# Reordering a fused layer: the u/z and C products on TensorE, fg's low part on VectorE, odd q_h casts on ScalarE

### What does this kernel compute?

```python
xn = _layernorm(x)                       # x: (16, 1024, 256)
# attention part: a linear recurrence along the tokens
pre = xn @ W_toP;  U = einsum('btd,dpa->btpa', xn, W_U);  Fg = sigmoid(xn @ W_F)
t = (U * W_V).sum(-1) + pre              # (b, t, 128)
lam = sigmoid(Fg @ W_lam);  u_in = t @ B_mat          # (b, t, 64)
s[t] = lam[t] * s[t-1] + u_in[t]
h = (t + s @ C_mat) @ W_fromP            # (b, t, 256)
# ffn part: ternary weights, squared relu, a low-rank term
g = bitlinear(xn, w_fc) + gate * (xn @ v.T @ fast_b.T @ u.T)   # hidden 1024
y = bitlinear(relu(g) ** 2, w_proj)
out = x + h + y
```

### Which lines change?

Six things move. On TensorE the u/z product goes from block 3 to block 2, ahead of `from_product`, and the C product goes from ahead of `project(i, 5)` in block 7 to behind it. fg's low part is taken by VectorE in place of GpSimd. On ScalarE the odd q_h casts become a second Square with q_h as output, straight behind the first; VectorE keeps the even ones. In VectorE's list z_low goes from block 4 to block 3, the moments from block 2 to block 4, and guess from block 4 to block 6. Semaphores follow.

```diff
             def relu(i, h):
                 act.wait_ge(p_ready, at(i, H, h + 1))
                 act.wait_ge(q_done, at(i, H, h - 1))
+                if h % 2:
+                    act.wait_ge(qh_odd_done, at(i, H // 2, h // 2))
...
                 act.activation(q_buf[:, h % QR, :], r_buf[:, h % 2, :], ACT.Square).then_inc(q_done, 1)
+                if h % 2:
+                    act.wait_ge(q_used, at(i, H, h + 1 - QR))
+                    act.activation(q_h[:, h % QR, :], r_buf[:, h % 2, :], ACT.Square).then_inc(qh_odd_done, 1)
...
+            def fg_low(i):                       # on VectorE; GpSimd's is gone
+                dve.wait_ge(fgh_done, at(i, 1, 1))
+                dve.wait_ge(decay_ready, at(i, 1, 0))
+                dve.tensor_tensor(fg_l[:, :], fg[:, :], fg_h[:, :], ALU.subtract).then_inc(fgl_done, 1)
...
             def split_q(i, h):
                 dve.wait_ge(q_done, at(i, H, h + 1))
                 dve.wait_ge(q_used, at(i, H, h + 1 - QR))
-                dve.tensor_copy(q_h[:, h % QR, :], q_buf[:, h % QR, :]).then_inc(qh_done, 1)
-                dve.wait_ge(qh_done, at(i, H, h + 1))
+                if h % 2:
+                    dve.wait_ge(qh_odd_done, at(i, H // 2, h // 2 + 1))
+                else:
+                    dve.tensor_copy(q_h[:, h % QR, :], q_buf[:, h % QR, :]).then_inc(qh_even_done, 1)
+                    dve.wait_ge(qh_even_done, at(i, H // 2, h // 2 + 1))
...
                     if h == 2 and not is_tile(i, 0):          # VectorE's tile_steps
                         y_scaled(i - 1)
-                    if h == 2 and two_more:
+                    if h == 3 and not last:
+                        fg_low(i + 1)
+                        z_low(i + 1, k + 1)
+                    if h == 4 and two_more:
                         moments(i + 2, k + 2)
-                    if h == 4 and two_more:
+                    if h == 6 and two_more:
                         guess(i + 2)
-                    if h == 4 and not last:
-                        z_low(i + 1, k + 1)
                     if h == 5 and not last:
                         decay_sum(i + 1)
...
                         if h == 2:                            # TensorE's tile_steps
                             gate_product(i + 1, k + 1)
-                        if h == 3:
                             uz_product(i + 1, k + 1)
...
-                        if h == 7:
-                            c_product(i + 1)
...
                     elif not first:
                         project(i - 1, h - LAG + H)
+                    if h == 7 and not last:
+                        c_product(i + 1)
```

More of the change, by code:

```diff
@@ L235, in build @@
         q_done = sem("q_done")
-        qh_done = sem("qh_done")
+        qh_even_done = sem("qh_even_done")
+        qh_odd_done = sem("qh_odd_done")
         ql_done = sem("ql_done")
@@ L369, in moments_of @@
                 assert steps[0] == POOL_STEPS
[L371 to L375, removed]
             pool.wait_ge(ident_ready, 3)
@@ L383, in _ @@
                 pool.tensor_tensor(lo, of, hi, ALU.subtract).then_inc(split_lo, 1)
-            fg_low(0)
             moments_of(1)
             def tile_steps(i, k):
-                if not is_tile(i, NT - 1):
-                    fg_low(i + 1)
                 if not (isinstance(i, int) and i + 2 >= NT):
@@ L691, in _ @@
             ins.then_inc(low_ready, 1)
+            fg_low(0)
             z_low(0, 0)
```

### What does the profiler show before the change?

One profiled execution on the slowest core, in us unless ns is written; L12 is line 12 of the kernel. 1 busy time (PEld: TensorE's weight loads), 2 busy tenths in 40 slices (PEclk: granted clock), 3 DMA queues, 4 the chain that ended last, 5 costly groups with the idle time before them and its releaser, 6 DMA issues.

```text
span 832.2 us, 15341 instructions
## 1 busy us (share of the span) xinstructions
PE 802.6 (96%) x4752; PEld 693.0 (83%) x4752; DVE 661.9 (80%) x1232; ACT 490.6 (59%) x808; POOL 244.4 (29%) x753
## 2 busy tenths in 40 slices
PE   2699999999999999999999999999999999999997
PEld 2588888888888888888888888888888888888876
DVE  4868878877887877888887788787788888788774
ACT  3555666565665556566566566555656655655663
POOL 4431223332223333222333322333322233332200
PEclk9989999999999999999999999999999999999999
DMA  8000111101111110111110111111011111011001
GB/s 268 2 1 1 52 51 51 52 3 51 52 51 50 50 30 20 50 50 50 50 50 12 39 50 50 50 50 38 12 50 50 50 50 50 21 31 51 26 26 52
DMA packets 37949, 37.41 MB, mean 45 GB/s; under 512 B 2704, under 2 KB 37280, under 8 KB 37920
## 3 DMA queue, kind: packets, MB, share of 16 engines
q1 hardware_dynamic: 36000, 36.51, 14.1%
q10 hardware_dynamic: 1920, 0.54, 0.4%
HBM read 20.27 MB, written 16.78 MB: 45 GB/s over the span
## 4 chain that ended last, share of the span: by engine, by line
PE 94%; DVE 2%; issue 2%; POOL 1%; ACT 0%; DMA 0%; DVEq 0%
PE bank L826 29%; PE bank L818 28%; PE bank L755 16%; PE bank L819 7%; PE bank L807 6%; PE bank L768 4%; PE bank L797 1%; PE bank L788 1%; PE bank L787 1%; PE bank L798 1%; DVE sign L659 0%; DVE xn L558 0%; PE bank L876 0%; DVE s_row_inv L713 0%; DVE y_sb L609 0%
## 5 line engine op out<-in xcount | busy, mean ns | idle before, releaser
L446 ACT ACTIVATE r_buf<-bank,s 128x512 f32<-128x512 f32 x256 | 176.4, 689 | 293.0 <-PE bank L819 293.0
L826 PE MATMUL bank<-tern,q_h 128*128 128x256 f32 x1024 | 254.6, 283 | 0.8 <-DVE q_l L603 0.8
L826 PE MATMUL bank<-tern,q_l 128*128 128x256 f32 x1024 | 250.8, 279 | 0.0
L601 DVE CAST q_h<-q_buf 128x512 fp32r<-128x512 f32 x256 | 130.3, 509 | 138.2 <-ACT q_buf L452 136.9
L818 PE MATMUL bank<-xT_h,tern 128*128 128x512 f32 x512 | 202.4, 395 | 0.5 <-ACT low_st L495 0.5
L818 PE MATMUL bank<-xT_l,tern 128*128 128x512 f32 x512 | 202.8, 396 | 0.0
L826 PEld LDWEIGHTS bank<-tern,q_h 128*128 128x128 f32 x1024 | 192.6, 188 | 9.8 <-DVE q_l L603 1.0
L826 PEld LDWEIGHTS bank<-tern,q_l 128*128 128x128 f32 x1024 | 192.5, 188 | 8.5
L603 DVE TENSOR_TENSOR q_l<-q_buf,q_h 128x512 fp32r<-128x512 f32 x256 | 179.2, 700 | 8.8
L375 POOL TENSOR_TENSOR fg_l<-fg,fg_h 128x512 fp32r<-128x512 f32 x32 | 41.6, 1301 | 457.0 <-ACT fg_h L426 457.0
L452 ACT ACTIVATE q_buf<-r_buf 128x512 f32<-128x512 f32 x256 | 161.3, 630 | 10.9
(11 more groups left out here) (136 smaller groups left out, 1170.9 us busy)
## 6 DMA issues: line engine op xcount, KB each, us to landing
xbuf<-L_attn_x SPq DMA_DIRECT2D x32, 512.0 KB, 4.5
out<-obuf SPq DMA_DIRECT2D x31, 512.0 KB, 3.2
wfc_nat<-L_ffn_w_fc SPq DMA_DIRECT2D x1, 1024.0 KB, 11.8
wpj_nat<-L_ffn_w_proj SPq DMA_DIRECT2D x1, 1024.0 KB, 9.2
wu_nat<-L_attn_W_U SPq DMA_DIRECT2D x1, 512.0 KB, 8.6
out<-obuf SPq DMA_DIRECT2D x2, 256.0 KB, 2.2
wv_all<-L_attn_W_V ACTq DMA_DIRECT2D x1, 256.0 KB, 5.4
wtop_nat<-L_attn_W_toP ACTq DMA_DIRECT2D x1, 128.0 KB, 6.6
```

Of the source, the lines that this page charges most:

```text
L446: act.activation(r_buf[:, h % 2, :], p_bank[h % 2][:, :], ACT.Relu, scale=s1[:, h:h + 1]).then_inc(r_done, 1)
L601: dve.tensor_copy(q_h[:, h % QR, :], q_buf[:, h % QR, :]).then_inc(qh_done, 1)
L826: ins = pe.matmul(dst, m[:, h % QR, c * P:(c + 1) * P], tern2[:, h, :], start=False, stop=(h == H - 1 and m is q_l), skip_group_check=True)
```

### What were the times without the change?

| what | before |
|---|---|
| time, median of 3 | 835.07 us (834.87 to 835.65) |
| profiled execution | 834.0 us, its span 832.2 us |
| busy: PE, DVE, ACT, POOL | 96%, 80%, 59%, 29% |
| granted TensorE clock | 0.993 of full speed |
| one tile: C product at 508.51 and again at 533.03 us | 24.52 us |
| start of hidden(i, h), h = 2, 3, 4, 5, 6, 7, 0 | 515.11, 520.19, 523.69, 526.26, 528.36, 531.86, 534.53 us |
| from one TensorE pass of 512 columns to the next; of 256 | 0.23 us; 0.12 us |
| ScalarE: relu, square, z_st (mean of one) | 0.69, 0.63, 0.59 us |
| VectorE: q_h cast, q_l (mean of one) | 0.51, 0.70 us |
| VectorE: scan, then the two parts of s_st, in that tile | 1.20, 0.42, 0.69 us |
| VectorE: four bn_stats (moments), four xn (norm), in that tile | 1.39, 1.38 us |
| GpSimd: fg_l | 1.30 us |
| GpSimd: a Newton step, start to start, VectorE idle; VectorE busy | 0.28; 0.72 us |

### Did it help?

The edit cost 12.3% of the run time.

The changed kernel took 938.16 us (936.32 to 938.42) beside 834.97 us for the kernel before, measured together: a ratio of 1.1231, 95% interval 1.1212 to 1.1251. It is slower by 103.2 us.

What follows compares the result with a forecast made beforehand. TensorE was taken to bound the kernel, held by the chain to the C product; waits of 1.4 + 2.2 = 3.6 us a tile, about 108 us in 30 tiles, less little for the removed waits, gave 943 us, range 903 to 968.

Steps and rivals of the forecast that it cites:

- TensorE streams but for two short waits a tile: Waits of about 0.3 us each at the C and W_fromP products; removing both gains at most 10 us in all.
- The C product has no slack: On TensorE: it starts when s_st's low part is done, near 535.2 us, but TensorE is ready at 533.8: 1.4 us a tile.
- guess comes late, its Newton steps hold norm: Twelve GpSimd steps, 0.28 to 0.72 us each, end near 537.5 to 538; TensorE's transposes of xn wait 2.2 us more.
- ScalarE's odd casts hold z_high and q_l(5): The new odd cast precedes z_st's high part, done 525.4 us, with VectorE idle before z_low; square(5)'s cast holds q_l(5) until 532.6.
- The sum, 3.6 us a tile in 30 tiles, 108 us: Waits at C product and transposes, 1.4 + 2.2 us a tile over a gapless 24.2 to 24.5, give 943 us.
- The strongest way to the other side: ScalarE's and VectorE's chains hold more slack than counted, so only the two removed waits show: 825 us; chance of faster 0.06.

### Why was the prediction right, and which step of it failed?

Predicted were 943 us and a range of 903 to 968; measured 938.16. The main cause of the slowdown is where VectorE's list now takes the moments and guess: with these two calls put back the changed kernel took 846.6 us instead of 938.2, and with VectorE's new order alone the kernel before went from 834.5 to 892.4 us.

- *TensorE streams but for two short waits a tile, worth at most 10 us.* Right. TensorE's two moves alone gave 826.6 us beside 834.6, and a tile went from 24.5 to 24.2 us.
- *The C product has no slack, and s_st, behind the moments, comes 1.4 us after TensorE is ready.* Right: the C product waited 1.31 to 1.40 us in the tiles from 400 to 607 us. The times on the way fit as well. Counted from the transposes (511.2 us in the tile that the forecast started from), z_low was forecast at 14.2 us, decay_sum at 18.2 and the end of s_st at 24.0; they came at 14.2, 18.1 and 23.9. With the moments in their old block the C product no longer waited at all.
- *guess comes late, its Newton steps hold norm, and the transposes wait 2.2 us more.* Right: they waited 2.1 to 2.4 us, and norm itself 1.0 to 1.3 us for GpSimd. With one Newton round instead of three norm did not wait for GpSimd and the time fell by 45 us to 893.0. The steps took 0.20 us beside VectorE's scan and up to 0.65 us beside its subtractions, and ended 4.6 us after guess (571.59 to 576.22 us), a little sooner than the forecast 4.8 to 5.3 us. The Trainium skill, page "SBUF — State Buffer", section "SBUF: two separate sides", says that VectorE and GpSimd hold a shared pair of ports as an exclusive lock, taken among others by a VectorE operation with two SBUF inputs. By that, a step beside q_l, which has two, waits for its end, and the trace agrees: 574.74 + 0.65 = 575.39 us, and q_l ended at 575.33.
- *ScalarE's odd casts hold z_high and q_l(5) and so lengthen the chain.* The waits came where they were forecast (5.43 us at z_low, 0.63 us at q_l), but as a cost this step failed: with all casts back on VectorE the kernel took 941.1 us. z_high then comes 0.6 us sooner, but the casts stand on VectorE in the same chain, and guess waits 0.37 us for the variance that GpSimd has not finished. Here the cast moved within the chain; it was not added to it.
- *The sum, 3.6 us a tile in 30 tiles, 108 us.* Mis-sized in two ways that nearly cancel. The waits are 3.5 us a tile over a gapless tile of 24.2, but a tile before took 24.5, so only 3.2 us are new, 95 us in 30 tiles. Against that stands a term that the prediction lacked: after the waits TensorE's granted clock fell to half in five tiles, 1.6 us each, 8 us. So the waits were forecast well, but that 943 lies within 5 us of the measured time is partly luck.
- *The strongest way to the other side: the chains hold more slack than counted, 825 us.* They hold none where it matters. VectorE idles for 5.4 us a tile, but ahead of z_low, where it can't be used by what stands behind in the list. TensorE's moves alone do come near that time (826.6 us).

Why the parts together cost more than apart: VectorE's order cost 57.8 us on the old order of TensorE, but its moments and guess alone cost 91.5 us with the rest of the change present. TensorE's moves, which made the kernel before 8 us faster, work against VectorE's new order: with the u/z product in block 2, hidden(3) comes later, and with it relu(3), z_high and all that hangs on z_low. Two kernels with VectorE's new order and all casts on VectorE, which differ by TensorE's order and by the engine of fg's low part, show it: relu(3) came 10.4 us after the transposes in the one and 11.6 in the other, guess 20.2 and 21.4, and a tile took 26.5 and 27.7 us, the whole 892.4 and 941.1. The 1.2 us make 36 us in 30 tiles, and seven tiles drawn out by the clock make 11 of the other 13. With VectorE's old order the same late relu(3) cost nothing: in the kernel with TensorE's moves alone it came 11.6 us after the transposes as well, and a tile took 24.2 us.

With moments and guess back the changed kernel was still 20 us slower than with TensorE's moves alone (846.6 and 826.6), 0.67 us a tile, and the transposes waited 0.9 us instead of 0.2 to 0.3. Most of this arises ahead of decay_sum, which came 16.8 us after the transposes instead of 16.3. Whether it is z_low's place ahead of q_l(3) or the odd cast ahead of z_high was not tried.

### What carries over to other kernels?

In a list that an engine runs in order, work without a waiting reader (moments) goes where the engine stands still, not between a late input and the result that TensorE waits for. Before a short instruction is moved back, count what it starts on another engine: guess takes 0.17 us, but twelve dependent steps hang on it, 4.4 us, and the deadline is theirs. Try moves together before they are added up: the one that won 8 us alone made VectorE's new order cost more. A busy share of 80% that falls to 64% is no relief when the chain is the limit.

### What did the runs show of the hardware?

TensorE's clock fell though, from tile to tile, it was never idle for more than 2.4 us at once. In the changed kernel the granted clock was 0.50 from 550 to 552 us, after waits of 1.31 and 2.41 us with 1.7 us of work between them, and matmuls of 512 columns then started 0.43 us apart instead of 0.23. It struck five tiles of the changed kernel, and seven with the same two waits and all casts on VectorE; eight where a single wait of 2.1 to 2.3 us was left (moments back); none where the C product waited 1.3 to 1.4 us and the transposes 0.9 to 1.0 (one Newton round), or 1.1 to 1.2 and 1.2 to 1.5 us (VectorE's order alone). Why it struck these tiles and not the others with the same waits is open. So about 8 of the 45 us that one Newton round gave, and 13 of 62 us that moments alone back left over the kernel before, are clock and not waiting. The Trainium skill, page "TensorE: Matmul & The Clock Gate", section "HAM oscillation — how this bites in real kernels", tells of a kernel that starts cold again after waits for data. The trace agrees in part: here the granted clock fell to 0.50 behind waits for another engine, but only in some of the tiles.

A small GpSimd step also took 0.65 us beside VectorE's decay_sum, which has one input in PSUM and one in SBUF (start 568.39 us in the changed kernel, 527.73 us in the kernel before). It took 0.20 us beside z_low (524.25 us, kernel before) and beside the scan (571.84 us, changed kernel), which have so too. Which property tells them apart stays open.
